# Layer 9's windowed attention: queries masked by slot in place of keys masked by head

## The edit

The copies of the keys are gone, and with them GpSimd's part of the layer. Instead VectorE makes four copies of the queries. Copy u keeps, in each 32-row quadrant, the 8 rows of slot u, so unit u holds heads u, 4+u, 8+u and 12+u. A head is then scored by a matmul over the 32 rows of its quadrant, 256 keys wide, and the four heads of a unit write to four banks; the banks hold two units at a time. The units are scored in pairs: 0 and 1 at the start, 2 and 3 after the transposes of unit 1. Filler matmuls are placed differently, and the loop on TensorE goes unit by unit. The bias and the mask of the queries are one VectorE operation.

```diff
...
         SLOT = 32
         vals_self = sb("vals_self", [P, NT, 16, SLOT])
         negmax = [sb(f"negmax{i}", [P, 4]) for i in range(3)]
-        kheads_self = big.rearrange("p (h t) -> p h t", h=16)
-        KHEADS_A = 8
-
-        def keys_by_head(eng, signal, width, k, start, end):
-
-            for h in range(start, end):
-                eng.tensor_scalar(kheads_self[:, h, 0:width], k, w("hm8", h, h + 1), None, ALU.mult).then_inc(sig(signal), 1)
-
-        def kheads_ready(pe, h):
-            if h < KHEADS_A:
-                pe.wait_ge(sig("self_kheads_a"), h + 1)
-            else:
-                pe.wait_ge(sig("self_kheads_a"), KHEADS_A)
-                pe.wait_ge(sig("self_kheads_b"), h + 1 - KHEADS_A)
-
         def self_out_pe(pe, before, divided, streams, out_name):
             pe.wait_ge(sig("self_divided"), before["divided"] + divided)
             for s, st in enumerate(streams):
...
         L3A_UNITS = 4
         probT_before = [joined[:, 2 + i, :] for i in range(2)]
+
+        slot_mask = sb("slot_mask", [P, 4])
+        q_slot = big[:, 0:4 * P].rearrange("p (u t) -> p u t", u=4)
+
+        def l3a_score(u, r, side):
+
+            return bank[r][:, 2 * P * (u % 2) + P * side:2 * P * (u % 2) + P * side + P]
+
+        def l3a_scores(u, side):
+
+            return psum[:, 0:4 * 512].rearrange("p (r c) -> p r c", r=4)[:, :, 2 * P * (u % 2) + P * side:2 * P * (u % 2) + P * side + P]
+
+        def l3a_scores_pe(pe, u):
+            pe.wait_ge(sig("l3a_q_slots"), u + 1)
+            if u >= 2:
+
+                pe.wait_ge(sig("self_exp"), l1a_total["exp"] + 2)
+            for r in range(4):
+                rows = slice(32 * r, 32 * r + 32)
+                mm = nc.tensor.matmul(bank[r][:, 2 * P * (u % 2):2 * P * (u % 2) + 2 * P], q_slot[rows, u, :], qT[rows, 1, 0:2 * P],
+                                      start=True, stop=True)
+            mm.then_inc(sig("self_scores"), 1)
+
         def l3a_pe(pe):
             x_ready(pe, own, 9)
             loaded(pe, "l3a_vb")
+            nc.tensor.matmul(bank[4][:, 0:P], w("l3a_q"), own.x, start=True, stop=True).then_inc(sig("self_projected"), 1)
             nc.tensor.matmul(bank[1][:, 0:2 * P], w("l3a_k"), window[:, :], start=True, stop=True).then_inc(sig("self_projected"), 1)
-            nc.tensor.matmul(bank[0][:, 0:P], w("l3a_q"), own.x, start=True, stop=True).then_inc(sig("self_projected"), 1)
             for i in range(2):
                 mm = nc.tensor.matmul(bank[5][:, P * i:P * i + P], window[:, P * i:P * i + P], w("l3a_v"), start=True, stop=True)
             mm.then_inc(sig("self_values"), 1)
-            keep_clock_up(pe, WARM_STEPS, 6)
-            pe.wait_ge(sig("l3a_qk_kept"), 3)
-            for step in range(L3A_UNITS + 3):
-                u = step
-                if u < L3A_UNITS:
-                    kheads_ready(pe, 4 * u + 3)
-                    if u >= 2:
-                        pe.wait_ge(sig("self_exp"), l1a_total["exp"] + u - 1)
-                    for h in range(4):
-                        mm = nc.tensor.matmul(bank[2 + u % 2][:, P * h:P * h + P], qT[:, 0, 0:P], kheads_self[:, 4 * u + h, 0:P],
-                                              start=True, stop=True)
-                    for h in range(4):
-                        mm = nc.tensor.matmul(bank[u % 2][:, P * h:P * h + P], qT[:, 0, 0:P], kheads_self[:, 4 * u + h, P:2 * P],
-                                              start=True, stop=True)
-                    mm.then_inc(sig("self_scores"), 1)
-                u = step - 2
-                if 0 <= u < L3A_UNITS:
-                    pe.wait_ge(sig("self_exp"), l1a_total["exp"] + u + 1)
-                    if u >= 1:
-                        pe.wait_ge(sig("l3a_probT"), 2 * u)
-                    for h in range(4):
-                        mm = nc.tensor.transpose(bank[4][:, P * h:P * h + P], expd[u % 2][:, P * h:P * h + P], ident)
-                    mm.then_inc(sig("self_transposed"), 1)
-                u = step - 3
-                if 0 <= u < L3A_UNITS:
-                    pe.wait_ge(sig("l3a_probT"), 2 * u + 2)
-                    if u == 0:
-                        pe.wait_ge(sig("l3a_v_biased"), 2)
-                        pe.wait_ge(sig("self_v_kept"), l1a_total["v_kept"] + 1)
-
-                    for k, turned in ((1, probT), (0, probT_before)):
-                        for h in range(HEADS4):
-                            mm = nc.tensor.matmul(bank[6][SLOT * h:SLOT * h + SLOT, P * u:P * u + P], vals_self[:, k, 4 * u + h, :],
-                                                  turned[u % 2][:, P * h:P * h + P], start=k == 1, stop=k == 0, skip_group_check=True)
-                    mm.then_inc(sig("self_weighted"), 1)
-
-                    keep_clock_up(pe, WARM_STEP + u, 5)
+            keep_clock_up(pe, WARM_STEP, 6)
+            pe.wait_ge(sig("l3a_k_kept"), 2)
+            for u in range(2):
+                l3a_scores_pe(pe, u)
+            keep_clock_up(pe, 2 * WARM_STEPS, 6)
+            for u in range(L3A_UNITS):
+                pe.wait_ge(sig("self_exp"), l1a_total["exp"] + u + 1)
+                if u >= 1:
+                    pe.wait_ge(sig("l3a_probT"), 2 * u)
+                else:
+                    pe.wait_ge(sig("l3a_q_slots"), 4)
+                for h in range(4):
+                    mm = nc.tensor.transpose(bank[4][:, P * h:P * h + P], expd[u % 2][:, P * h:P * h + P], ident)
+                mm.then_inc(sig("self_transposed"), 1)
+                if u == 1:
+                    for v in (2, 3):
+                        l3a_scores_pe(pe, v)
+                keep_clock_up(pe, 2 * WARM_STEP, 7)
+                pe.wait_ge(sig("l3a_probT"), 2 * u + 2)
+                if u == 0:
+                    pe.wait_ge(sig("l3a_v_biased"), 2)
+                    pe.wait_ge(sig("self_v_kept"), l1a_total["v_kept"] + 1)
+                for k, turned in ((1, probT), (0, probT_before)):
+                    for h in range(HEADS4):
+                        mm = nc.tensor.matmul(bank[6][SLOT * h:SLOT * h + SLOT, P * u:P * u + P], vals_self[:, k, 4 * h + u, :],
+                                              turned[u % 2][:, P * h:P * h + P], start=k == 1, stop=k == 0, skip_group_check=True)
+                mm.then_inc(sig("self_weighted"), 1)
+                keep_clock_up(pe, 2 * WARM_STEP, 7)
             pe.wait_ge(sig("l3a_slots_kept"), 1)
             for u in range(L3A_UNITS):
                 mm = nc.tensor.transpose(bank[5][:, P * u:P * u + P], wide_out[:, 0, P * u:P * u + P], ident)
...
         def l3a_act(act):
             act.wait_ge(sig("l3a_before_bk"), 1)
-            act.wait_ge(sig("self_projected"), l1a_total["projected"] + 1)
-            nc.scalar.activation(qT[:, 1, P:2 * P], bank[1][:, P:2 * P], ACT.Identity, bias=vec("l3a_bk")).then_inc(sig("l3a_qk_kept"), 1)
+            act.wait_ge(sig("self_projected"), l1a_total["projected"] + 2)
+            nc.scalar.activation(qT[:, 1, P:2 * P], bank[1][:, P:2 * P], ACT.Identity, bias=vec("l3a_bk")).then_inc(sig("l3a_k_kept"), 1)
             nc.scalar.activation(qT[:, 1, 0:P], bank[1][:, 0:P], ACT.Identity, scale=has_before, bias=before_bk[:, :])\
-                .then_inc(sig("l3a_qk_kept"), 1)
-            act.wait_ge(sig("self_projected"), l1a_total["projected"] + 2)
-            nc.scalar.activation(qT[:, 0, 0:P], bank[0][:, 0:P], ACT.Identity, bias=vec("l3a_bq")).then_inc(sig("l3a_qk_kept"), 1)
+                .then_inc(sig("l3a_k_kept"), 1)
             for u in range(L3A_UNITS):
                 act.wait_ge(sig("l3a_negmax"), u + 1)
                 if u >= 2:
                     act.wait_ge(sig("self_transposed"), l1a_total["transposed"] + u - 1)
                 for h in range(4):
-                    ins = nc.scalar.activation(expd[u % 2][:, P * h:P * h + P], bank[2 + u % 2][:, P * h:P * h + P], ACT.Exp,
+                    ins = nc.scalar.activation(expd[u % 2][:, P * h:P * h + P], l3a_score(u, h, 0), ACT.Exp,
                                                bias=negmax[u % 2][:, h:h + 1])
                 ins.then_inc(sig("self_exp"), 1)
             act.wait_ge(sig("self_weighted"), l1a_total["weighted"] + L3A_UNITS)
...
                 .then_inc(sig("self_v_kept"), 1)
         def l3a_dve(dve):
-            dve.wait_ge(sig("l3a_qk_kept"), 2)
-            keys_by_head(nc.vector, "self_kheads_a", 2 * P, qT[:, 1, 0:2 * P], 0, KHEADS_A)
+            loaded(dve, "hm8")
+            chain(dve, "dve", nc.vector.tensor_reduce(slot_mask[:, :], w("hm8").rearrange("p (r u) -> p u r", r=4), X, ALU.add))
+            dve.wait_ge(sig("self_projected"), l1a_total["projected"] + 1)
+            for u in range(L3A_UNITS):
+                nc.vector.tensor_scalar(q_slot[:, u, :], bank[4][:, 0:P], vec("l3a_bq"), slot_mask[:, u:u + 1], ALU.add, ALU.mult)\
+                    .then_inc(sig("l3a_q_slots"), 1)
+
             def heads4(v):
                 return v.rearrange("p (h k) -> p h k", h=4)
             def all4(v):
```

(68 more changed lines are left out.)

## What the kernel has to compute

```python
def _L3_attn_ref(x, wq, bq, wk, bk, wv, bv, wo, bo):
    H, D, W = (NUM_HEADS, HEAD_DIM, WINDOW)      # 16, 8, 128
    q = proj(wq, bq)
    k = proj(wk, bk)
    v = proj(wv, bv)
    idx = jnp.arange(T)[:, None] + jnp.arange(W)[None, :] - (W - 1)
    valid = idx >= 0
    idxc = jnp.clip(idx, 0, T - 1)
    kw = k[:, :, idxc]
    vw = v[:, :, idxc] * valid[None, None, :, :, None]
    scores = jnp.einsum('bhtd,bhtwd->bhtw', q, kw)
    scores = jnp.where(valid[None, None], scores, 0.0) / np.sqrt(D)
    attn = jax.nn.softmax(scores, axis=-1)
    ctx = jnp.einsum('bhtw,bhtwd->bhtd', attn, vw)
    out = ctx.transpose(0, 2, 1, 3).reshape(B, T, C)
    return out @ wo.T + bo
```

## Baseline

| what | value |
|---|---|
| median of 3 runs | 346.07 us (346.0 to 346.83) |
| span of the profiled execution, slowest core (6) | 343.2 us |
| spans of all cores | 340.5 to 343.2 us |
| TensorE matmul busy | 307.3 us (90%) |
| VectorE busy | 185.1 us (54%) |
| ScalarE busy | 169.2 us (49%) |
| GpSimd busy | 65.0 us (19%) |
| layer 9 on core 6, its first matmul to the next layer's first | 280.57 to 307.72 us |

### Its profile

One profiled execution on the slowest core, in us unless ns is written; L12 is line 12 of the kernel. 1 busy time (PEld: TensorE's weight loads), 2 busy tenths in 40 slices (PEclk: granted clock), 3 DMA queues, 4 the chain that ended last, 5 costly groups with the idle time before them and its releaser, 6 DMA issues.

```text
span 343.2 us, 5274 instructions; the slowest of 8 cores (340.5 to 343.2 us)
## 1 busy us (share of the span) xinstructions
PE 307.3 (90%) x1957; PEld 195.0 (57%) x1957; DVE 185.1 (54%) x394; ACT 169.2 (49%) x347; POOL 65.0 (19%) x85
## 2 busy tenths in 40 slices
PE   6898799999988799899998899988897897899887
PEld 2477688455453345564665668734454457546685
DVE  0744573575674767767685197249332118624452
ACT  1555543556434757666675455536742552233412
POOL 1552298006699000000000000000000017000000
PEclk9999999999999989999999999999999999899999
DMA  7995000000000000000000370000000000000000
GB/s 160 310 323 208 1 3 1 0 2 0 0 0 1 2 0 3 0 2 2 2 1 3 97 292 2 2 0 1 2 0 0 0 2 0 3 0 2 0 2 8
DMA packets 2329, 12.31 MB, mean 36 GB/s; under 512 B 512, under 2 KB 640, under 8 KB 1920
## 3 DMA queue, kind: packets, MB, share of 16 engines
q1 hardware_dynamic: 2304, 11.98, 11.0%
HBM read 11.91 MB, written 0.07 MB: 35 GB/s over the span
## 4 chain that ended last, share of the span: by engine, by line
PE 51%; issue 23%; DVE 12%; ACT 5%; POOL 4%; DMA 3%; SPq 1%; POOLq 0%; DVEq 0%; ACTq 0%
PE psum L778 5%; PE psum L1348 5%; PE psum L1329 3%; PE psum L1228 3%; PE psum L714 3%; PE psum L983 3%; PE psum L1409 3%; POOL big L1105 3%; DMA w_sb<-in_weights 3%; PE psum L727 2%; PE psum L221 2%; PE psum L1332 2%; PE psum L233 2%; PE psum L2067 2%; POOL big L1118 2%
## 5 line engine op out<-in xcount | busy, mean ns | idle before, releaser
L221 PE MATMUL psum<-ident 128*128 128x512 bf16 x192 | 51.0, 382 | 0.0
L1470 DVE TENSOR_REDUCE negmax<-psum 128x1 f32<-128x384 f32 (+3 forms) x48 | 28.6, 597 | 12.5 <-PE psum L1332 12.3
L983 PE MATMUL psum<-x_pad,w_sb 128*128 128x512 f32 x64 | 29.3, 598 | 0.5 <-DVE big L1055 0.5
L1437 ACT ACTIVATE expd<-psum,negmax 128x384 f32<-128x384 f32 (+3 forms) x41 | 21.1, 540 | 14.7 <-DVE negmax L1470 14.5
L221 PEld LDWEIGHTS psum<-ident 128*128 128x128 bf16 x192 | 18.6, 99 | 15.8 <-issue 1.1
L1775 POOL MEMSET big<- 128x4 f32 x1 | 0.1, 104 | 114.2 <-DVE x_pad L282 114.2
L778 PE MATMUL psum<-vals,probT 128*128 128x27 f32 (+7 forms) x148 | 20.5, 276 | 0.0
L824 DVE TENSOR_REDUCE smax<-psum 128x4 f32<-128x308 f32 x28 | 13.2, 472 | 12.4 <-PE psum L714 12.4
L778 PEld LDWEIGHTS psum<-vals,probT 128*128 128x128 f32 (+1 forms) x148 | 18.4, 191 | 2.1 <-issue 2.0
L714 PE MATMUL psum<-kheads,qT 128*128 128x308 f32 (+1 forms) x72 | 19.1, 383 | 0.3
L1105 POOL TENSOR_TENSOR big<-big 128x512 f32<-128x512 f32 x10 | 14.4, 1456 | 24.8 <-DVE big L1082 24.8
(11 more groups left out here) (383 smaller groups left out, 648.8 us busy)
## 6 DMA issues: line engine op xcount, KB each, us to landing
w_sb<-in_weights SPq DMA_DIRECT2D x1, 3264.0 KB, 11.6
w_sb<-in_weights SPq DMA_DIRECT2D x1, 2048.0 KB, 18.2
w_sb<-in_weights SPq DMA_DIRECT2D x1, 1104.0 KB, 21.5
w_sb<-in_weights SPq DMA_DIRECT2D x1, 896.0 KB, 9.5
w_sb<-in_weights SPq DMA_DIRECT2D x1, 832.0 KB, 23.0
w_sb<-in_weights SPq DMA_DIRECT2D x1, 720.0 KB, 24.0
w_sb<-in_weights SPq DMA_DIRECT2D x1, 704.0 KB, 11.4
ints_sb<-in_ints SPq DMA_DIRECT2D x1, 512.0 KB, 11.8
```

The lines of the kernel that those rows point to most:

```text
L221: nc.tensor.matmul(bank[b].rearrange("p (n c) -> p n c", n=4), ident16[:, :], ident16[:, :].unsqueeze(1).broadcast_to([P, 4, P]), start=Tr ...
L983: nc.tensor.matmul(bank[n], w("l0f_w1", 512 * e + P * blk, 512 * e + P * blk + P), x_all, start=True, stop=True)\
L1437: ins = nc.scalar.activation(l1a_exp[u % 3][:, keys * n:keys * n + keys], bank[u % 3][:, keys * n:keys * n + keys], ACT.Exp, bias=negmax[u ...
L1470: nc.vector.tensor_reduce(negmax[u % 3][:, 0:nh], bank[u % 3][:, 0:nh * keys].rearrange("p (h k) -> p h k", h=nh), X, ALU.max, negate=True ...
```

## Measured

The kernel now needs 0.65% more time.

The changed kernel took 348.65 us in the median (348.06 to 349.0) against 346.45 us for the kernel before in the same runs. The ratio is 1.0065, 95% interval 1.0044 to 1.0085: about 2.2 us slower. One disturbed run of each kernel is in the medians but not in the ratio and the range; without it they are 348.3 and 346.07 us. The profiled execution has a span of 346.2 us on its slowest core, core 7.

A forecast was written before the change was run, and what follows sets the result against it. The prediction took one chain of waits through layer 9 as the bound, first GpSimd's key masking, then VectorE's steps with short TensorE steps between. From 346.07 us, less 0.8 saved and 0.2 more for the clock, it gave 345.5, range 344.3 to 347.2.

The forecast's parts named there:

- the masked key copies leave the chain and unit 0 is scored earlier: Start of layer 9: GpSimd's 5.49 us of key masking goes, and units 0 and 1 can score near 282.4.
- the 32-row score matmuls overlap: TensorE's scores in layer 9: they overlap as the 32-column ones do, so a pair of units costs about 0.9 us.
- the more serial loop gives the early start back: Layer 9's loop: selects wait for pairs of units and earlier exponentials, giving back nearly all of the early start.
- two cycles of 3.0 us: Loop after unit 1's split at 294.25: weighting 0.6, filler 0.43, transposes 0.6, split 1.35 each; last weighting put at 300.45.
- this is 0.8 us earlier than before: End of layer 9's loop: last weighting starts at 300.45 against 301.27 before, saving 0.8 us at the full clock.
- The term of -0.8 us: The forecast's saving in layer 9 at the full clock, from the last weighting's earlier start.
- a low clock would take back a part of those 0.8 us: TensorE in layer 9: new idle gaps near 292 to 294 may bring back half clock; about +0.2 us.
- one gap, TensorE's wait for the split of unit 1: Layer 9, near 292 to 294: new TensorE idle gaps that may bring the half clock (1.2 GHz) back.
- scores that do not overlap: Strongest way to a slower kernel: each pair costs 3.4 us, both on the chain, time about 350; slower by over 0.3%: 0.20.
- two filler matmuls behind each weighting lie on the chain with 0.43 us: Layer 9's loop on TensorE: filler between weighting and transposes counts 0.43 us in each cycle of about 3.0 us.

## Looking back

### Why the prediction was wrong

The main cause of the measured slowdown is TensorE's clock. In the changed layer TensorE is idle between its short steps (1.63 us ahead of the first weighting, 2.2 us ahead of the second), its granted clock falls to half on five of eight cores of the traced execution, and the layer takes 27.1 to 29.1 us there instead of 26.2. With 27 more filler matmuls in the gaps, the useful work in the same order, the clock stayed full on every core, the layer took 26.2 us on all, and the kernel 346.21 us (ratio to the kernel before 0.9998, 0.9975 to 1.0021) instead of 348.65.

- That the masked key copies leave the chain and unit 0 is scored earlier: right. VectorE's first select starts 3.0 us into the layer (core 7), where it was 5.5 us before (core 6).
- That the 32-row score matmuls overlap: right, with the size a little low. The scores of a pair of units took 1.15 us at the full clock, where 0.9 was forecast. The score records before were 0.11 us apart for 128 columns, so by an estimate 16 records of 256 columns in a row would be 3.5 us. The Trainium skill, "TensorEngine Tiling (Array Packing)", section Key Properties, says that different tiles can execute weight loads and matmuls in parallel; the trace agrees, 1.15 us against the 3.5 of the estimate.
- That the more serial loop gives the early start back: right at the full clock. The forecast put the last weighting 19.9 us after the layer's first matmul, and on a core that kept its clock it starts at 19.8 (301.83 us, the layer having begun at 282.03). By the forecast's own terms the last weighting would start at 300.25 us and not at 300.45: the split of unit 1 ends at 294.25, and two cycles of 3.0 us follow. The slip of 0.2 us changes nothing of what follows.
- That this is 0.8 us earlier than before: wrong, and the first step that failed. The forecast compared with 301.27 us on core 6, the one core of the kernel before whose clock had fallen in this layer (27.1 us for the layer, the other seven 26.1 to 26.2). On core 7 of the same trace, at the full clock, the last weighting starts 19.7 us into the layer, against 19.8 now. The term of -0.8 us measured 0: at the full clock the change gains nothing. Even a repaired core 6 would have given little, as core 7 had a span of 343.0 us beside its 343.2.
- That a low clock would take back a part of those 0.8 us: the right mechanism, much too small, and the step that decides the outcome. The term stood at about +0.2 us (345.5 is 346.07 less 0.8 and 0.2 more) and measured 0.9 us on two cores and 2.7 to 2.9 us on three. The forecast named one gap, TensorE's wait for the split of unit 1 (VectorE's two products behind that unit's transposes). All five cores fell behind it, and on the two that fell only there the price was 0.9 us, as on core 6 before. It passed over the gap ahead of it, 1.63 us of waiting for the split of unit 0. Behind that one three cores fell as well, and the fall stretched filler, transposes and the second pair of scores, all of which VectorE was waiting for (4.40 us instead of 2.82). On core 7 the third select then starts 12.7 us into the layer, where it is 11.1 at the full clock: 1.6 of the 2.8 us. As the slowest core sets the time, it is the 2.8 us of core 7 that counts. Terms 0 and +2.8 instead of -0.8 and +0.2 give 348.9 from 346.07; 348.65 was measured. That they meet so closely is partly luck, as the 2.8 is of one core in one execution.
- The way to a slower kernel that the forecast named, scores that do not overlap, was not the one that came.
- That two filler matmuls behind each weighting lie on the chain with 0.43 us: right at the full clock, where the transposes start 0.44 us behind them. They are not the loss. With no filler between the first scores and the end of the loop, the clock fell on all cores, the layer took 30.5 to 31.5 us and the kernel 350.4 us (ratio 1.0112, 1.0082 to 1.0141).
- The order has a price of its own: with the scores of units 2 and 3 ahead of the first weighting, the layer takes 24.9 to 25.0 us at the full clock, and the kernel 345.25 us (ratio 0.9965, 0.9947 to 0.9983). About half of the 2.5 us of the early start went there: VectorE stood 2.82 us idle before the third select, and 1.33 us with the scores moved. The loop's cycle takes from the rest: the last three weightings start 3.0 us apart at the full clock, where before (core 7) they were 2.1 and 1.45 us apart.

The Trainium skill, "TensorE: Matmul & The Clock Gate", section What's actually happening, puts it as "the default state is throttled, and activity releases the throttle". On activity the runs here agree: more of it without more useful work, clock 1.00; none in the gaps, clock 0.62 to 0.67.

What stays open is why cores that run the same instructions with nearly the same gaps differ: three of eight lost nothing in the changed kernel and three lost most. No run here controls that. Nor was it tried to fill one of the two gaps alone, or to leave out only the fillers behind the weightings.

### What to carry to other kernels

Before taking a time as the base of a sum, look at the granted clock of that stretch on every core: a profile of the slowest core may show the one core that lost its clock, and a saving read from it may be only that loss. When a change takes matmuls off TensorE but leaves the stage bound by another engine, count on the clock as well: the gaps that the removed work leaves can cost it, as they did here. Price the steps on the chain at half the clock for the worst core, or fill the gaps up to just short of the wait's end. Look at every gap on the chain, not only the longest: the shorter one here cost the more (1.6 us against 1.2 on core 7). With several cores and the slowest as the metric, a loss that hits only some of them can be paid nearly in full, as here, where the kernel lost 2.2 us and the worst core's layer 2.7 to 2.9. Or it can hardly be paid at all: with the second pair of scores moved ahead, four cores lost 1.5 us of clock and the time was not told apart from that with the gaps filled as well (345.25 and 345.32 us).

### What the runs showed of the hardware that was not expected

- In one execution of one kernel, the same stretch of instructions kept the full clock on three cores and was granted a mean of 0.88 to 0.94 on five. In the kernel before, the clock fell on one of eight.
- A filler matmul in a gap cost nothing measurable: 27 more of them left the layer at 26.2 us to 0.1, with TensorE busy 3.97 of 4 us. Two that stood behind each weighting, where nothing is waited for, take 0.44 us of the chain by the trace.
- The granted clock fell to half in a loop whose longest idle gaps on TensorE were 1.63 and 2.21 us (core 7), in the kernel before behind one of 1.00 us (core 6), and on other cores it held through gaps of the same length.
